# A graph attention layer regrouped from 392 columns of edges into 416 tiles of 128 edges, each within one block of 128 nodes

## What was changed

The source rows are gathered for 416 tiles of up to 128 sorted edges, each tile within one of 25 blocks of 128 nodes; an edge window can serve two blocks, with the edges of the other block masked out. The target rows aren't gathered: the whole head table is loaded to SBUF once, and TensorE spreads a block's rows to the edges with a 0/1 matrix that VectorE builds by comparison. Edge attributes and weights are each split in three BF16 parts for the encoding. The scores of 8 tiles are turned, the maximum of each run is found by a scan up and a scan down, and the results are turned back. TensorE sums a tile's weighed rows by node with a second 0/1 matrix. Scans over the 416 tiles join nodes that cross tiles. The tables for this (windows, node numbers, flags, attribute parts) are built in the pooling layers 2 and 3, where the ring of gathered columns is 49 deep instead of 56. Lines of the diff that only declare are cut.

```diff
+TILES = 416
+WINDOW = 5 * P + 1
...
+class Tiles:
...
+    def windows_act(self, act):
+        g, rows = self.g, self.g.edge_rows
+        act.copy(self.planes[:, 0, :], rows[:, :, DST]).then_inc(self.planes_ready, 1)
+        act.copy(self.planes[:, 1, :], rows[:, :, SRC]).then_inc(self.planes_ready, 1)
+        act.copy(self.planes[:, 2:5, :], rows[:, :, 0:3].rearrange("p c f -> p f c")).then_inc(self.planes_ready, 1)
+        act.dma_start(self.upto.rearrange("(p b) -> p b", b=NB), g.upto[:]).then_inc(self.upto_stored, 16)
+        act.wait_ge(self.upto_stored, 16)
+        act.dma_start(self.ends[0:self.QUART, :], self.upto[P - 1:P - 1 + P * (NB - 1):P].rearrange("(a n) -> a n", a=1)
+                      .broadcast_to([self.QUART, NB - 1]), allow_slow_non_contiguous=True).then_inc(self.ends_loaded, 16)
...
+    def windows_pool(self, pool):
+        g, q = self.g, slice(0, self.QUART)
+        pool.wait_ge(self.windows_stored, 48)
+        pool.wait_ge(self.window_chosen, 1)
+        pool.wait_ge(self.planes_ready, 3)
+        for k in range(4):
+            pool.indirect_dma_start(out=g.edge_window[q, k, :], out_offset=None, in_=self.windows,
+                                    in_offset=bass.IndirectOffsetOnAxis(ap=self.window[q, k:k + 1], axis=0))\
+                .then_inc(self.q.sem, 16)
...
+    def tables_dve(self, dve):
+        g, q, n = self.g, slice(0, self.QUART), self.QUART
+        ch = self.ch = Chain(dve, self.chain)
+        W = g.edge_window
+        dst, before = W[q, :, 0:P], W[q, :, 5 * P]
+        dve.wait_ge(self.q.sem, self.q.at(64))
+        ch.link(dve.tensor_scalar(self.first_node[q], self.block[q], float(P), None, ALU.mult))
+        ch.link(dve.tensor_tensor(self.local[q], dst, self.first_node[q].unsqueeze(2).broadcast_to([n, 4, P]), ALU.subtract))
+        ch.link(dve.tensor_scalar(self.within[q], self.local[q], 0.0, None, ALU.is_ge))
+        ch.link(dve.scalar_tensor_tensor(out=self.within[q], in0=self.local[q], scalar=float(P), in1=self.within[q],
+                                         op0=ALU.is_lt, op1=ALU.mult))
+        ch.link(dve.scalar_tensor_tensor(out=self.local[q], in0=self.local[q], scalar=1.0, in1=self.within[q],
+                                         op0=ALU.add, op1=ALU.mult))
+        ch.link(dve.tensor_scalar(self.local[q], self.local[q], -1.0, None, ALU.add))
+        dve.tensor_copy(self.local_b[q], self.local[q]).then_inc(self.local_ready, 1)
+        ch.mark(dve.memset(self.flags[q, :, 1, 0:1], 1.0))
+        ch.link(dve.tensor_tensor(self.flags[q, :, 1, 1:P], self.local[q, :, 1:P], self.local[q, :, 0:P - 1], ALU.not_equal))
+        dve.tensor_scalar(self.flags[q, :, 0, :], self.flags[q, :, 1, :], -BIG, None, ALU.mult).then_inc(self.flags_ready, 1)
...
+    def tables_act(self, act):
+        g, n = self.g, self.QUART
+        act.wait_ge(self.local_ready, 1)
+        act.dma_start(g.tile_nodes.rearrange("(p c e) -> p c e", c=4, e=P), self.local_b[0:n]).then_inc(self.stored, 16)
+        act.wait_ge(self.flags_ready, 1)
+        for h in range(H):
+            act.dma_start(g.tile_flags.rearrange("(p c) h a e -> p c h a e", c=4)[:, :, h, :, :], self.flags[0:n]).then_inc(self.stored, 16)
+        act.wait_ge(self.attr_ready, 1)
+        act.dma_start(g.tile_attr.rearrange("n (p c e) -> p n c e", c=4, e=P), self.attr_part[0:n]).then_inc(self.stored, 16)
+        act.wait_ge(self.stored, 160)
...
-    RING = 7 if first else 8
+    RING = 7
...
+                if windows:
+                    g.tiles.windows_act(act)
+                if tables:
+                    g.tiles.tables_act(act)
...
+                    if windows and j == 3:
+                        g.tiles.split_encode(dve)
+                    if windows and j == 10:
+                        g.tiles.windows_dve(dve)
+                    if tables and j == 2:
+                        g.tiles.tables_dve(dve)
+                    if tables and j in (4, 5, 6):
+                        g.tiles.attr_dve(dve, j - 4)
+                    if tables and j == 9:
+                        g.tiles.take_dve(dve)
...
+    B, PAIRS, QUADS = 8, 4, 2
+    BATCHES = TILES // B
+    W, A, L = D + 2 * H, D + H, HD + 1
+    QUART, SLOTS = TILES // 4, 3 * B
...
+        rows = sb("rows", [P, NB, A])
+        at_src = sb("at_src", [P, SLOTS, W])
+        spread = sb("spread", [P, 2, B * P])
+        nodes = sb("nodes", [P, 2, B * P], BF16)
+        stack = sb("stack", [30, 2, B * P], BF16)
+        flags = sb("flags", [B * H, 2, 2, P + 1])
+        score = sb("score", [P, 2, B, H])
...
+            @block.sync
+            def _(sp):
+                table_v = table.rearrange("(q j) f -> j q f", j=P)
+                for q in range(0, NB, R):
+                    sp.dma_start(rows[:, q:q + R, :], table_v[:, q:q + R, 0:A]).then_inc(rows_loaded, 16)
+                sp.wait_ge(ready, 3)
+                def load(i):
+                    k = i % 2
+                    cols = slice(B * P * i, B * P * (i + 1))
+                    if i >= 2:
+                        sp.wait_ge(spread_built, i - 1)
+                    sp.dma_start(nodes[:, k, :], g.tile_nodes[cols].rearrange("(a n) -> a n", a=1).broadcast_to([P, B * P]))\
+                      .then_inc(nodes_in[k], 16)
+                    if i >= 2:
+                        sp.wait_ge(encoded, PAIRS * (i - 1))
+                    for j in range(3):
+                        sp.dma_start(stack[9 * j:9 * j + 9, k, :], g.tile_attr[:, cols]).then_inc(stack_in[k], 16)
+                    if i >= 2:
+                        sp.wait_ge(tops_cut, i - 1)
+                    sp.dma_start(flags[:, k, :, 0:P], g.tile_flags[B * i:B * (i + 1)].rearrange("t h a e -> (t h) a e"))\
+                      .then_inc(flags_in[k], 16)
+                def store(i):
+                    sp.wait_ge(evicted, B * (i + 1))
+                    sp.dma_start(states_v[:, B * i:B * (i + 1), :], state[:, i % 2, :, :]).then_inc(states_stored[i % 2], 16)
+                for i in range(BATCHES + 4):
+                    if i < BATCHES:
+                        load(i)
+                    if i >= 4:
+                        store(i - 4)
...
+            @block.gpsimd
+            def _(pool):
+                for t in range(TILES):
+                    if t >= SLOTS and t % 4 == 0:
+                        pool.wait_ge(weighed, (t - SLOTS) // 4 + 1)
+                    pool.indirect_dma_start(
+                        out=at_src[:, t % SLOTS, :], out_offset=None, in_=table,
+                        in_offset=bass.IndirectOffsetOnAxis(ap=g.tile_src[:, t:t + 1], axis=0))\
+                        .then_inc(at_quad(t // 4)[0].sem, 16)
+                pool.wait_ge(weighed, quads)
+                for k in range(2):
+                    pool.wait_ge(states_stored[k], 16 * len(range(k, BATCHES, 2)))
+                for index, to, q in ((g.row_last, 0, ends_got), (g.row_first, 4, firsts_got)):
+                    for k in range(4):
+                        pool.indirect_dma_start(
+                            out=at_src[0:QUART, to + k, :], out_offset=None, in_=states,
+                            in_offset=bass.IndirectOffsetOnAxis(ap=index[0:QUART, k:k + 1], axis=0)).then_inc(q.sem, 16)
+                pool.wait_ge(to_pool, 1)
+                for k in range(4):
+                    pool.indirect_dma_start(
+                        out=states, in_=at_src[0:QUART, 4 + k, :], in_offset=None,
+                        out_offset=bass.IndirectOffsetOnAxis(ap=g.row_first[0:QUART, k:k + 1], axis=0)).then_inc(firsts_stored.sem, 16)
+                pool.wait_ge(firsts_stored.sem, firsts_stored.at(64))
+                for b in range(NB):
+                    i, k = b // R, b % R
+                    if i >= 2 and k == 0:
+                        pool.wait_ge(used_rows, i - 1)
+                    pool.indirect_dma_start(
+                        out=at_src[:, 8 + R * (i % 2) + k, :], out_offset=None, in_=states,
...
+            @block.tensor
+            def _(pe):
+                def front(p, blocks):
+                    i, j = p // PAIRS, p % PAIRS
+                    if j == 0:
+                        pe.wait_ge(stack_in[i % 2], 48 * (i // 2 + 1))
+                        pe.wait_ge(spread_built, i + 1)
+                    if p >= 1:
+                        pe.wait_ge(enc_taken, p)
+                    for t in range(2):
+                        at = P * (2 * j + t)
+                        end = pe.matmul(ps_e[:, t * D:(t + 1) * D], stack[:, i % 2, at:at + P], g.encode[:], start=True, stop=True)
+                    end.then_inc(encoded, 1)
+                    if p >= 2:
+                        pe.wait_ge(prod_done, p - 1)
+                    for t in range(2):
+                        at = P * (2 * j + t)
+                        end = pe.matmul(ps_h[:, 2 * (p % 2) + t, 0:A], spread[:, i % 2, at:at + P],
```

(179 more changed lines are left out.)

## The program it belongs to

```python
def _L1_gnn_ref(x, W, a_src, a_dst, edge_W, edge_b, bias, edge_attr, edge_index):
    H, D = 8, 32
    h = (x @ W.T).reshape(n, H, D)
    h_src, h_dst = h[src], h[dst]
    alpha = jnp.einsum('ehd,hd->eh', h_src, a_src) + jnp.einsum('ehd,hd->eh', h_dst, a_dst)
    enc = jax.nn.relu(edge_attr @ edge_W.T + edge_b).reshape(-1, H, D)
    alpha = alpha + jnp.sum(enc * h_dst, axis=-1)
    alpha = jnp.where(alpha >= 0, alpha, 0.2 * alpha)
    amax = jax.ops.segment_max(alpha, dst, num_segments=n)
    ex = jnp.exp(alpha - amax[dst])
    denom = jax.ops.segment_sum(ex, dst, num_segments=n)
    attn = ex / jnp.maximum(denom[dst], 1e-10)
    return jax.ops.segment_sum(h_src * attn[..., None], dst, num_segments=n) + bias
```

## The kernel as it stood

| what | value |
|---|---|
| time, median of 3 runs | 4000.12 us |
| profiled execution, own time | 4000.42 us |
| span of its profile | 3998.6 us |
| busy share: PE, DVE, ACT, POOL | 42%, 46%, 17%, 58% |
| TensorE clock granted, mean | 0.622 of full |
| attention loop's gathers | 784 |
| HBM read and written | 366.76 MB, 248.06 MB |

### Its profile

The page is one execution under the profiler, slowest core; times in us unless marked ns, Lnnn a source line. Parts: engine busy times, 40 slices in busy tenths (PEclk is TensorE's granted clock), DMA queues, the critical chain, the costliest instruction groups (busy, mean ns, idle before and its releaser), DMA issues. The chain is left out here.

```text
span 3998.6 us, 37717 instructions
## 1 busy us (share of the span) xinstructions
PE 1695.8 (42%) x8184; PEld 1223.5 (31%) x8184; DVE 1825.4 (46%) x4948; ACT 681.9 (17%) x2106; POOL 2330.7 (58%) x2404
## 2 busy tenths in 40 slices
PE   3540008300037200033899954333333333139995
PEld 2320005100023100023899941111111111039995
DVE  4334434333354333366000045777777777651223
ACT  2114411000002000011333321111111111011110
POOL 3777766777757777751222207777777777503331
PEclk8555556555565555565999975555555555559997
DMA  4666654666644666631313334555555555315434
GB/s 121 204 204 207 208 194 162 209 206 204 203 146 160 204 203 209 207 113 44 116 58 100 99 99 138 163 158 163 163 157 163 159 161 163 95 47 175 144 109 123
DMA packets 204759, 615.93 MB, mean 154 GB/s; under 512 B 53446, under 2 KB 75860, under 8 KB 204290
## 3 DMA queue, kind: packets, MB, share of 16 engines
q0 software_dynamic: 111552, 309.31, 27.4%
q1 hardware_dynamic: 79316, 286.86, 18.9%
q10 hardware_dynamic: 13806, 18.84, 1.9%
HBM read 366.76 MB, written 248.06 MB: 154 GB/s over the span
## 5 line engine op out<-in xcount | busy, mean ns | idle before, releaser
L1059 POOL DMA_INDIRECT sb_layer_state<-dram_table,sb_src_at x1176 | 1144.0, 973 | 438.3 <-issue 437.4
L1095 DVE SCALAR_TENSOR_TENSOR sb_layer_state<-sb_layer_state,sb_keep_neg 128x256 f32<-128x256 f32 x1173 | 570.0, 486 | 935.3 <-DMA sb_layer_state<-dram_table,sb_src_at 858.5
L1445 POOL DMA_INDIRECT sb_att_at_dst<-dram_head_table,sb_att_dst_slot x392 | 386.2, 985 | 203.7 <-issue 118.8
L1445 POOL DMA_INDIRECT sb_att_at_src<-dram_head_table,sb_att_src_slot x392 | 392.8, 1002 | 119.4 <-issue 104.8
L1984 PEld LDWEIGHTS ps_L_ffn_h<-sb_new,sb_L_ffn_w_in 128*128 128x128 f32 x3840 | 451.4, 193 | 9.6 <-issue 1.9
L1984 PE MATMUL ps_L_ffn_h<-sb_new,sb_L_ffn_w_in 128*128 128x128 f32 x3840 | 452.6, 277 | 2.4 <-ACT sb_new L2028 2.4
L2134 POOL DMA_INDIRECT dram_L_ffn_rows_out<-sb_new,sb_L_ffn_place x120 | 118.0, 983 | 493.7 <-DVE sb_new L2081 282.3
L1484 PE MATMUL ps_att_e<-sb_encode,sb_att_group_t 48*128 48x512 f32 x392 | 352.4, 1075 | 22.2 <-ACT sb_att_group_t L1398 20.9
L1182 PE MATMUL ps_layer_y<-sb_ident,sb_layer_state 128*128 128x128 f32 x6 | 2.1, 448 | 840.2 <-DVE sb_layer_state L1095 840.2
L1996 PE MATMUL ps_L_ffn_o<-sb_L_ffn_w_out,sb_new 128*128 128x256 f32 x1408 | 323.4, 379 | 0.0
L1478 PE MATMUL ps_att_g<-sb_ident,sb_att_edge_group 128*48 128x128 f32 x49 | 18.7, 381 | 618.9 <-PEq L1476 618.9
(11 more groups left out here) (326 smaller groups left out, 2883.4 us busy)
## 6 DMA issues: line engine op xcount, KB each, us to landing
dram_states<-sb_layer_state SPq DMA_DIRECT2D x165, 896.0 KB, 4.4
dram_head_states<-sb_att_state SPq DMA_DIRECT2D x98, 544.0 KB
sb_L_ffn_w_in<-in_L_ffn_w_dram SPq DMA_DIRECT2D x38, 512.0 KB
sb_layer_state<-dram_table,sb_src_at POOLq DMA_INDIRECT x1176, 3.0
sb_L_ffn_w_in<-in_L_ffn_W_dram SPq DMA_DIRECT2D x11, 1024.0 KB
sb_L_ffn_w_out<-in_L_ffn_W_dram SPq DMA_DIRECT2D x11, 1024.0 KB
sb_L_ffn_w_out<-in_L_ffn_w_dram SPq DMA_DIRECT2D x19, 512.0 KB
dram_table<-sb_cur SPq DMA_DIRECT2D x10, 640.0 KB, 2.9
```

What stands on the lines that cost most here:

```text
L1059: pool.indirect_dma_start(out=state[:, c % U, :], out_offset=None, in_=table, in_offset=bass.IndirectOffsetOnAxis(ap=g.src_at[:, c:c + 1], ...
L1095: dve.scalar_tensor_tensor(out=state[:, c % U, :], in0=state[:, (c - 1) % U, :], scalar=g.keep_neg[:, c:c + 1], in1=state[:, c % U, :], op ...
L1445: pool.indirect_dma_start(out=rows[:, k, :], out_offset=None, in_=table, in_offset=bass.IndirectOffsetOnAxis(ap=slot[:, k:k + 1], axis=0))\
```

## Measured

Run time went down by 1.8%.

The kernel took 3926.99 us, the median of four runs (3922.63 to 3931.03), against 4000.01 us before in the same series. The ratio is 0.9817 (95% interval 0.98 to 0.9834): 73 us less. The profiled execution took 3931.03 us, its span is 3927.8 us.

A forecast was written before the change was run, and what follows sets the result against it. Attention was taken as bound by GpSimd's gathers, then by VectorE and TensorE with their waits: 54 steps of 14.7 us (794 us), 25 us start and 120 us tail make 940 us against 1085; kernel 3860 us, range 3740 to 3970.

The forecast's parts named there:

- The gathers give up the loop: Attention loop: GpSimd's gathers fall from 784 to 416, 541 us at 1.3 us each, and another engine becomes the bound.
- VectorE's 11.9 us of work a batch: Attention loop, per 8 tiles: products, reductions, weighings, 0/1 builds, spread matrix and scans on VectorE, against 10.4 us of gathers.
- TensorE between two clock levels: Attention loop: TensorE needs 16.6 us a batch at 1.2 GHz, as the bound, or 8.3 at 2.4 GHz, and may fall back.
- a float32 product at the low level: TensorE in the attention loop: a product of 264 to 272 columns, two instructions, takes about 0.9 us at 1.2 GHz.
- A batch of 14.7 us: Attention loop: time taken per 8 tiles, between 13.7 us at the high clock level and 17.5 at the low one.
- a wait for the batch's last product: Attention loop: VectorE waits behind TensorE's sums of four tiles, 1.8 us at the high clock level, 3.6 at the low.
- The 17.5 us that it named for the low level: Attention loop: forecast length of one batch with TensorE at the low clock level, against 13.7 us at the high one.
- The start: Ahead of the attention loop: the table load and first gathers take 25 us.
- the tail: After the attention loop: 8 more gathers, float32 products and scans over 416 tiles, some 120 us, an estimate; 75 us before.
- the tables in the pooling layers 2 and 3: Layers 2 and 3: building the tables lies behind the gathers there and adds some 5 us.
- The attention before: Attention stage of the kernel before the change: taken as 1085 us long, against a forecast 940 us after.
- The way to no gain, the low clock throughout at 17.5 to 18 us a batch: Attention: clock stays 0.50, TensorE sets 960 us of loop, stage 1110 us, kernel about 4030 us; chance of slower 0.09.

## Looking back

### Why the prediction was right in its direction and counted twice the gain

The cause of the outcome: the loop was bound by 784 gathers of 1.3 us and has 416 now, which took it from 1035 us to 929 us. With each tile gathered twice in the new loop, 832 gathers, the kernel took 4181.6 us, 255 us more than the change and more than before it. That number of gathers sets the pace again. The gain is 73 us and not more because the new loop isn't bound by any engine's work: of 908 us TensorE was busy for 685, VectorE for 555 and GpSimd for 399. TensorE's and VectorE's queues, each in program order, wait for each other: with the last pair of expansions put ahead of the turn-back and the first sums, and the loads of the block numbers put where TensorE waits anyway, the same work took 3754.2 us, 173 us less than the change.

- **The gathers give up the loop: right.** The forecast took 1.3 us a gather for 416 gathers. They took 0.995 us and some 0.3 us of issue, and GpSimd waited 385 us for free buffers. The two terms that it named for the kernel before, 779 us busy and 323 us idle for 784 gathers, make 1.4 us and not 1.3; 1.3 holds because 85 us of the idle time lie ahead of the first gather.
- **VectorE's 11.9 us of work a batch: somewhat too much.** The product of 528 elements took 0.703 us (0.70 forecast), the reduction 1.24 (1.25), the weighing 1.21 (1.2), but the spread matrix 0.72 (1.1). VectorE was busy for 555 of 908 us, 10.7 us a batch of 17.3.
- **TensorE between two clock levels: right, but its products were taken too short.** The granted clock of the loop was 0.82, made of stretches at 0.50 and at 1.00 in every batch that was looked at. In one of them it fell behind 3.7 us in which TensorE had 0.3 us of work. The Trainium skill, page "TensorE: Matmul & The Clock Gate", section "HAM oscillation — how this bites in real kernels", describes a kernel whose TensorE falls back to the low clock in every tile because it waits between bursts; by that, the trace agrees, only that here it waits for VectorE and not for a DMA. The forecast had 0.9 us for a float32 product at the low level and half of it at the high one; the expansions took 1.07 us and 0.58 us.
- **A batch of 14.7 us: wrong, and this is the step that failed.** It measured 17.3 us. The forecast added to VectorE's work a wait for the batch's last product, which stands in TensorE's queue behind the sums of four tiles, and charged 1.8 us at the high level and 3.6 at the low one, the sums alone. In the loop VectorE waited 6.7 us a batch for TensorE, 6.0 of it for expansions. In a batch looked at closely the long wait was 5.5 us: the sums took 3.35 us, of which VectorE waited out 2.8, and behind them came 2.7 us of encoding and expansion of the pair itself, which the forecast had not put into the wait. It also left out that TensorE stands still before that, 3.4 us, for VectorE's scans and weighing, so the two waits follow one another instead of overlapping. The 17.5 us that it named for the low level don't follow from its terms either: 11.9 and 3.6 make 15.5.
- **Not seen at all: the loads of the block numbers.** Eight register loads from SBUF stand in TensorE's queue at the head of each batch. In the change's order they hide behind products: with constants in their place, which give some tiles the rows of a neighbouring block at the same sizes, the kernel took 3908.4 us, 19 us less. With the last pair moved forward they stood free, TensorE had nothing to run for 3.8 us, and the kernel took 3966.3 us, 39 us more than the change; without them the same order took 3735.2 us. So they are worth 19 us in one order and 231 us in the other.
- **The other terms: their errors gave back some of what the batches cost.** The start was forecast at 25 us and took 21 us, the tail 120 us and 92 us, the tables in the pooling layers 2 and 3 5 us and 4 us. The attention before was taken as 1085 us and measured 1097 us. The loop between start and tail took 908 us where the forecast had 54 steps of 14.7 us, 794 us: 114 us more, of which these four errors gave back some 45. That the total was only 67 us off is in part luck.
- **The way to no gain, the low clock throughout at 17.5 to 18 us a batch:** the batch came near that, but with a mean clock of 0.82 and for another reason. At a clock of 0.88 and with a fall in every batch, the changed order without loads took 13.6 us. What the clock alone costs was not isolated: products whose result nobody reads raised it from 0.82 to about 0.88, cut the long wait of a batch from 5.5 us to 3.3 us, and left TensorE idle for 2.4 us where the loads stand; the kernel took 3944.0 us, 17 us more than the change.

### What to carry to other kernels

When a change removes the bound, cost the new loop by the order in each queue and not by each engine's sum: write down, for every wait of the two fullest engines, what stands ahead of its releaser in the other queue. Judge a reordering together with the instructions without records, such as register loads, that it brings out of the shadow of queued work: here one edit cost 39 us, and with the loads moved too it gained 173 us. An idle time that the profile ascribes to issue, at the same place in every round, is the sign to look for them. Once the waits are gone, look at the old bound again: there GpSimd's wait for buffers fell from 385 us to 102 us.

### What the runs showed of the hardware that was not expected

Eight register loads from SBUF kept TensorE's queue for some 4 us. With the last pair of expansions moved forward, TensorE's weight loads stood idle for 4.17 us between the last one of the sums and the next one of the encoding; with constants in place of the loads that idle time was 0.36 us, as in the batch at 2812 us:

```profile
2812.07 0.11 PEld L1729 LDWEIGHTS ps_att_e<-sb_encode,sb_att_stack 30*128 30x128 bf16 x2 [0.36 <-issue]
```

The difference, 3.8 us, is some 0.5 us a load, an estimate. The Trainium skill, page "Runtime: NRT & Kernel Launch", section "Instruction fetch mechanics", puts a register load at about 200 ns, and means loads from HBM; an estimate from that page's figure would be 1.6 us for eight. Here, from SBUF, the stop was more than twice that, and the measurement decides.

GpSimd's gathers slowed in the three runs with that pair moved forward: 995 ns each in the change, 1173 ns with the move alone, at 18.05 us a batch, and 1237 ns with the move and the loads spread. So it is not that the loop grew denser. In these runs most batches have one gather of some 2.7 us, and it lies beside the three loads of the attributes that SyncE issues, as in the run with the move and constants:

```profile
2808.66 2.68 SPq L1664 DMA_DIRECT2D sb_att_stack<-dram_tile_attr  x3
2809.67 2.67 POOL L1687 DMA_INDIRECT sb_att_at_src<-dram_head_table,sb_tile_src  x1 [0.30 <-issue]
```

In the profile of the change the same issue took 0.99 us and the gathers beside it 0.94 us. Why the two delay one another was not tried.
